# The bias turn behind x1's matmuls, and fc2's second half turned into the accumulator banks

**Profiler page.** How to read it: one execution, slowest core, us unless ns; L and a number is a source line. 1 busy time by engine, 2 the same in 40 slices (tenths; PEclk the granted TensorE clock), 3 DMA queues, 4 the chain that set the end, 5 groups by cost and what they waited for, 6 DMA issues and landing times.

```text
span 230.3 us, 3355 instructions
## 1 busy us (share of the span) xinstructions
PE 223.4 (97%) x1118; PEld 185.7 (81%) x1118; DVE 143.6 (62%) x237; ACT 110.1 (48%) x180; POOL 39.4 (17%) x43
## 2 busy tenths in 40 slices
PE   7899999999999999999999999999999999999993
PEld 7788798878888897788898878788888888889893
DVE  1666779998749849976679945354644493225222
ACT  3446875696556465238485523264466352222220
POOL 2929002212004440500001000000044431000000
PEclk9999999999999999999999999999999999999999
DMA  4499773436457211451050023000500002304102
GB/s 137 110 319 152 96 113 102 70 62 101 70 81 115 42 16 18 73 75 26 3 91 1 0 34 50 11 0 0 85 9 0 0 0 43 46 6 68 26 0 91
DMA packets 73031, 13.49 MB, mean 59 GB/s; under 512 B 69022, under 2 KB 72438, under 8 KB 73014
## 3 DMA queue, kind: packets, MB, share of 16 engines
q1 hardware_dynamic: 72006, 12.21, 30.5%
q0 software_dynamic: 480, 0.53, 1.5%
q10 hardware_dynamic: 528, 0.52, 0.8%
HBM read 10.11 MB, written 2.10 MB: 53 GB/s over the span
## 4 chain that ended last, share of the span: by engine, by line
PE 83%; DVE 4%; DMA 4%; issue 3%; ACT 2%; POOL 1%; POOLq 1%; DVEq 0%; SPq 0%
PE hid_ps L749 12%; PE hid_ps L751 12%; PE hid_ps L750 12%; PE acc L749 11%; PE acc L750 11%; PE acc L751 11%; DMA bias_raw<-in_L_cond_experts_b_dram 3%; PE acc L971 1%; PE acc L970 1%; PE acc L969 1%; DMA idx<-in_itok_B_dram 1%; PE pairs L754 1%; PE pairs L866 1%; PE pairs L865 1%; PE pairs L867 1%
## 5 line engine op out<-in xcount | busy, mean ns | idle before, releaser
L1163 ACT ACTIVATE hid_hi<-hid_ps 128x512 fp32r<-128x512 f32 x32 | 19.1, 597 | 56.2 <-PE hid_ps L751 56.2
L1359 DVE SCALAR_TENSOR_TENSOR hid_lo<-hid_ps,hid_hi 128x512 fp32r<-128x512 f32 x32 | 21.9, 686 | 31.7 <-ACT hid_hi L1163 31.7
L1158 ACT ACTIVATE hid_hi<-hid_ps,bias 128x512 fp32r<-128x512 f32 x32 | 22.1, 689 | 34.0 <-PE hid_ps L751 33.8
L1177 DVE TENSOR_TENSOR hid_lo<-hid,hid_hi 128x512 fp32r<-128x512 f32 x32 | 22.2, 694 | 12.1 <-ACT hid L1161 12.0
L749 PE MATMUL hid_ps<-res_hi,wi_hi 128*128 128x512 f32 x64 | 25.6, 400 | 0.3 <-DVE hid_lo L1359 0.2
L749 PE MATMUL acc<-hid_hi,fc_hi 128*128 128x512 f32 x64 | 25.6, 400 | 0.0
L749 PE MATMUL hid_ps<-res_hi,fc_hi 128*128 128x512 f32 x64 | 25.6, 400 | 0.0
L751 PE MATMUL hid_ps<-res_hi,fc_lo 128*128 128x512 f32 x64 | 25.4, 396 | 0.0
L750 PE MATMUL acc<-hid_lo,fc_hi 128*128 128x512 f32 x64 | 25.4, 396 | 0.0
L751 PE MATMUL acc<-hid_hi,fc_lo 128*128 128x512 f32 x64 | 25.4, 396 | 0.0
L750 PE MATMUL hid_ps<-res_lo,fc_hi 128*128 128x512 f32 x64 | 25.3, 396 | 0.0
(11 more groups left out here) (197 smaller groups left out, 443.0 us busy)
## 6 DMA issues: line engine op xcount, KB each, us to landing
out_dram<-out_tok SPq DMA_DIRECT2D x24, 64.0 KB, 2.0
raw<-in_L_cond_fc_w_dram SPq DMA_DIRECT2D x2, 512.0 KB, 6.8
raw<-in_L_cond_wi_dram SPq DMA_DIRECT2D x16, 64.0 KB, 2.3
raw<-in_L_cond_wo_dram SPq DMA_DIRECT2D x32, 32.0 KB, 2.0
x_tok<-in_x_dram SPq DMA_DIRECT2D x16, 64.0 KB, 2.3
x_tok<-x_tok SPq DMA_DIRECT2D x32, 32.0 KB, 2.0
x_tok<-in_x_dram ACTq DMA_DIRECT2D x1, 512.0 KB, 3.4
raw<-in_L_cond_weight_dram SPq DMA_DIRECT2D x2, 256.0 KB, 2.8
```

What stands on the lines that cost most here:

```text
L1158: fn(dst, hid_ps[:, arg % 2], ACT.Gelu, bias=bias_fc1(j)).then_inc(hid_hi_s, 1)
L1163: fn(dst, hid_ps[:, arg % 2], ACT.Relu).then_inc(hid_hi_s, 1)
L1177: return v.tensor_tensor(lo, whole, hi.bitcast(F32), ALU.subtract)
L1359: v.scalar_tensor_tensor(out=hid_lo[:, s], in0=hid_ps[:, arg % 2], scalar=0.0, in1=hid_hi[:, s].bitcast(F32), op0=ALU.max, op1=ALU.subtrac ...
```

**Old kernel.**

| | before |
|---|---|
| time, median of 3 runs (lowest to highest) | 232.61 us (232.24 to 232.66) |
| the profiled execution's own time / its span | 232.02 us / 230.3 us |
| TensorE matmul busy | 223.4 us, 97% |
| VectorE busy | 143.6 us, 62% |
| ScalarE busy | 110.1 us, 48% |
| GpSimd busy | 39.4 us, 17% |
| mean granted TensorE clock | 0.998 |
| share of the chain of waits: TensorE / DMA | 83% / 4% |
| of it the load of the expert bias | 3% |

**Computes.**

```python
x = x + L0(x)   # x @ w0[subj].T + b0[subj]
x = x + L1(x)   # h = relu(x @ W1[lang] + b1[lang]); y = x + h @ W2[lang] + b2[lang]
                # layernorm(y) * gamma[lang] + beta[lang]
x = x + L2(x)   # h = gelu(x @ fc1_w.T + fc1_b)                (1024 hidden)
                # concat(h @ fc2_w.T + fc2_b, h @ experts_w[e].T + experts_b[e])
x = x + L3(x)   # h = relu(x @ (wi + LoRA).T); h @ (wo + LoRA).T
```

**Change tried.** The stage "bias" moves in PLAN from ahead of "x1_feat" to behind "diag", for TensorE (which turns) as for ScalarE (which copies the columns and adds b0 to beta). The area rule gets one exception: the turning of fc2's second half goes to area 3, the banks of acc, instead of one half of `pairs`. The choice between areas 0 and 1 of the stages that follow is then made with other occupants.

```diff
@@ make_plan
             ("b0", 0), ("w_hi", w0_), ("w_lo", w0_), ("l1a", 0), ("w_adapt", 0), ("b_fold", 0), ("w_pack", 0), ("h1", 0),
-            ("h1_lo", 0), ("l0", 0), ("l1b", 0), ("w_plain", fc1_0), ("w_hi", fc1_0), ("bias", 0), ("x1_feat", 0),
-            ("stats", 0), ("centre", 0), ("diag", 0), ("ln_out", 0), ("w_lo", fc1_0), ("x2_hi", 0), ("x_in", 1),
+            ("h1_lo", 0), ("l0", 0), ("l1b", 0), ("w_plain", fc1_0), ("w_hi", fc1_0), ("x1_feat", 0),
+            ("stats", 0), ("centre", 0), ("diag", 0), ("bias", 0), ("ln_out", 0), ("w_lo", fc1_0), ("x2_hi", 0), ("x_in", 1),
             ("x2_lo", 0), ("x_in_lo", 1)]
@@ make_areas
-        area = PROLOGUE_AREA[stage] if at < FIRST_UP else min((0, 1), key=lambda a: last[a][1])
+        if at < FIRST_UP:
+            area = PROLOGUE_AREA[stage]
+        elif stage == ("w_plain", (0, "fc2_1")):
+            area = 3
+        else:
+            area = min((0, 1), key=lambda a: last[a][1])
```

**Outcome.** New time over old: 0.9971, so close to no change.

| | before | after |
|---|---|---|
| time, median of 22 runs (lowest to highest) | 232.14 us (231.12 to 232.83) | 231.31 us (231.08 to 235.12) |
| ratio to before, 95% interval | | 0.9971 (0.9959 to 0.9984) |
| the profiled execution's own time / its span | 232.02 / 230.3 us | 231.26 / 229.6 us |
| TensorE matmul busy | 223.4 us, 97% | 224.2 us, 98% |
| share of DMA in the chain of waits | 4% | none listed |

The kernel became faster by 0.29% (0.16% to 0.41%), which is 0.67 us of 232.14. That ratio is not the ratio of the two medians: these differ by 0.83 us. The spans of the two profiles differ by 0.7 us. The ratio leaves out the one run of 235.12 us, in which the granted TensorE clock was 0.989 against 0.997 or more in the other runs after. The middle half of the runs lies within 1.0 us before (231.5 to 232.5) and within 0.3 us after (231.2 to 231.5).

A forecast was written before the change was run, and what follows sets the result against it. TensorE, busy for 97% of the span, was taken to bound the kernel. Terms of 0.7 + 0.2 = 0.9 us at most were taken as 0.8, so 232.6 becomes 231.8 us, between 231.3 and 232.4.

The forecast's parts named there:

- TensorE bounds the kernel: Whole kernel: TensorE is busy for 97% of the span; from about 37 us its matmuls stand back to back.
- The first hole: Start-up, ahead of x1's matmuls: the bias turn holds TensorE 0.50 us for its last DMA; with about 0.2 added, 0.7 us.
- The turn itself stays: Bias turn on TensorE: put behind x1's matmuls, some 2.9 us long, it finds its data but must still be done.
- The biases, copied late on ScalarE, still come in time: ScalarE behind the diagonals: copies at 18.68 to about 19.2, before the rounding that reads them at about 19.45.
- The second hole: Tile 1's first adapter matmul waits 0.39 us at 27.01; another area gains that and some 0.2, of which 0.2 us stays.
- The two terms together: Both start-up gains on TensorE summed: 0.7 + 0.2 = 0.9 us at most, 0.73 without the first estimate; 0.8 taken.

**Why the prediction was right in direction and range, and which terms were off.**

The kernel got faster by 0.67 us by the ratio (0.29%, 0.16% to 0.41%), 0.83 us by the medians, where 0.8 us was forecast. Main cause: TensorE, the engine that bounds the kernel, no longer stands still for the load of the expert's bias. With the bias turn moved alone the kernel took 231.28 us, against 231.31 for the full change, and 232.19 for the kernel before in the same series. With the load left out and the turn left in its old place it took 231.09 us, and the stretch from fc1's eight turns to tile 1's turns was 5.81 us long, against 5.82 with the turn moved and 6.38 before. The second part of the change, the accumulator banks, gained nothing.

- **TensorE bounds the kernel, and what it starts earlier at about 37 us reaches the end.** Right. It was 0.73 us ahead at 35.35, both traces take 194.2 us from there to the end, and the span is 0.7 us shorter. The only wait of TensorE on the way, 0.17 us at 95.17 in before, did not change that.
- **The first hole is the 0.50 us shown and some 0.2 more, 0.7 us.** The added 0.2 was too much. With the load left out, the turn in its old place began 0.97 us after the start of fc1's eight turns (13.89 to 14.86) and x1's first matmul 1.12 us after it; in before it was 1.54 (14.40 to 15.94) and 1.67 us. So in before's trace the load cost 0.55 to 0.57 us, and the stretches say the same: 6.38 - 5.81 = 0.57.
- **The turn itself stays.** Right, and it costs the same in both places. In the old place, without the wait, x1's first matmul came 1.12 us after the start of the eight turns, with the turn moved away 0.79 us: 0.33 us. In the new place x1's first matmul to tile 1's turns took 5.03 us instead of 4.71: 0.32 us. In before's trace only 0.13 us shows between the turn and x1's first matmul, as the rest of its price lies in the wait.
- **The biases, copied late on ScalarE, still come in time.** Right: the copies lay at 18.40 to 18.85 after, the first rounding that reads them at 19.40, and it waited for TensorE, not for them:

```profile
18.40 0.16 ACT L1010 ACTIVATE bias<-hid_ps 128x12 f32<-128x12 f32 x1
18.46 0.39 ACT L1014 ACTIVATE bias<-hid_ps,bias 128x1 f32<-128x1 f32 x2
19.40 1.52 ACT L1123 ACTIVATE res_hi<-pairs,bias 128x512 fp32r<-128x512 f32 x2 [0.55 <-PE pairs L905]
```

- **The second hole gives some 0.6 us, of which only 0.2 stays, as h1's low part holds TensorE again.** The mechanism was right: the first adapter matmul of tile 1 lost its wait of 0.39 us, and the second got one of 0.45 us for h1's low part from VectorE. The 0.2 was not: nothing stays. The term counted the whole slack of 0.23 us between the end of h1's low part and the matmul that needs it. But the matmul that was held started 0.14 us after VectorE's end (34.21 to 34.34), and the next one followed after 0.20 us instead of 0.11. 0.23 - 0.14 - 0.09 = 0. With the accumulator banks alone, bias turn to end of the span was 214.35 us in two profiles against 214.36 before, and the two ratios were 0.9982 (0.9966 to 0.9998) and 1.0011 (0.9982 to 1.0040).
- **The two terms together.** 0.7 + 0.2 at most was forecast, 0.8 taken; the two traces show 0.55 + 0. That 0.8 lies so close to the measured gain is in part luck: both terms were too large, and the trace of before, from which they were read, had a short wait for the load. That wait was 0.50 us, where two other profiles with the turn in the old place had 0.93 and 1.17. In the profile of the full change the load was issued at 9.1 us and landed after 6.9, at 16.0 us, and in that of the bias turn alone it landed at 9.1 + 7.6 = 16.7 us. In the old place the turn would have begun at 15.2 in both without the load, 0.97 us behind the eight turns; so by this estimate from the two traces it would have been held for 0.8 and 1.5 us. How long the wait is over many runs no profile shows.
- **The time itself.** The kernel before measured 232.14 us in the longer series, 0.47 us less than the 232.61 from which the forecast of 231.8 us was counted. So the measured 231.31 us lies at the very edge of the range of 231.3 to 232.4, although the gain was sized well.
- **Where the second part's gain could have been kept.** h1's low part stands on VectorE behind the split of fc1's second half. With that split put behind h1's parts on ScalarE and VectorE besides, the median was 230.68 us, and the wait at 34 us was gone. With that reorder but the old areas it was 231.28 us. Four of the twelve runs of the first of these were longer by over a microsecond. In the profiled run, one of the four, a load for tile 2 landed 1.0 us later than in the profile of the full change and became a wait of 1.22 us. That this is what made the other three long is read from one profile and was not tested further.

**What to carry to other kernels.**

Removing a hole on the engine that bounds the kernel is worth only the slack of the other engines' queue up to the next place where the two meet; look for that place, subtract what a held start costs, and if the rest is nothing, move the link in that queue first. A short job that waits for a late load belongs behind work that doesn't need it; its own price, 0.3 us here, is paid in either place, and a gap that ends with a wait can hide it. And where a wait ends with a load, one profile is one sample: judge such a change by the stretch between two fixed instructions in several traces as well as by the medians.

**What the runs showed of the hardware that was not expected.**

Five small loads, issued by GpSimd one after the other, took longer and longer to land, while large ones were in flight. The view of DMA issues of after, first 20 us (line by line: size, us from issue to landing), has GpSimd's loads into one tile in the order in which they were issued, from 6.6 to 9.1 us:

```profile
bias_raw<-in_L_cond_beta_dram POOLq DMA_DIRECT2D x1, 1.0 KB, 1.9
bias_raw<-in_L_cond_fc_b_dram POOLq DMA_DIRECT2D x1, 4.0 KB, 2.0
bias_raw<-in_L_cond_fc_b_dram POOLq DMA_DIRECT2D x1, 0.5 KB, 3.7
bias_raw<-in_L_cond_fc_b_dram POOLq DMA_DIRECT2D x1, 0.2 KB, 5.0
bias_raw<-in_L_cond_experts_b_dram POOLq DMA_DIRECT2D x1, 0.2 KB, 6.9
```

The last one, 0.2 KB, took 6.9 us; it took 6.5 in before, 7.6 with the bias turn alone, and 7.3 and 7.1 in the two profiles with the banks alone. In before's trace SyncE issued three loads of 512 KB at 8.47, 8.95 and 9.50 us, and the DMA engines were busy for all of 12 to 16 us. That these loads are what delays the small ones fits the times but was not tested by itself. The Trainium skill, DMA: Bandwidth & Descriptors, in the section on the anatomy of one DMA on the gpsimd path, fits a DMA at about 2.0 us plus its bytes over 436 GB/s. The first two loads agree (1.9 and 2.0 us); an estimate by that figure gives 2.0 us for the last too, and here the measurement of 6.9 decides.

A matrix turn of 12 rows, whose own record lasts 0.20 to 0.23 us, costs TensorE 0.33 us between fc1's eight turns and x1's matmuls (1.12 against 0.79 us), and 0.32 us between x1's matmuls and those on the diagonals (5.03 against 4.71 us).
